# The routed stage's order on GpSimd: a tile's sum and root ahead of the gather for a later tile

## Chip, cores and metric

One core of one Trainium2 chip. The time is that of one execution on the device in microseconds (us); the median of several is given. The engines have their own instruction streams, each worked off in order, and meet through semaphores: PE is TensorE, DVE is VectorE, ACT is ScalarE, POOL is GpSimd, SP is SyncE.

## What is computed

A layer of causal linear attention with an MLP, then a mixture of experts. The change lies in the last part, of which this is the core (x has 4096 tokens of 256 numbers; there are 8 experts with an inner size of 512):

```python
h = x + layernorm(attention_block(layernorm(x)))
t = layernorm(h).reshape(-1, 256)
logits = t @ gate_w
top_id, score = argmax(logits), sigmoid(max(logits))
g = einsum('th,ehi->eti', t * score, rt_gate)
u = einsum('th,ehi->eti', t * score, rt_up)
y = einsum('eti,eih->eth', silu(g) * u, rt_down)
routed = y of each token's own expert
shared = silu(t @ sh_gate) * (t @ sh_up) @ sh_down
out = h + layernorm(shared + routed)
```

## The kernel before

The kernel runs in stages. The attention stage takes 16 steps of 256 tokens and writes h, the normalised rows t and their transposes to scratch tensors in device memory. The shared stage computes the shared expert, while the routing is worked out: each token gets a slot in a table that is sorted by expert, padded to full tiles of 128 rows. The table of row numbers is loaded back to SBUF (`from_i`, `to_i`).

The routed stage, in the last quarter of the time, runs over `NRT` = 39 tiles of 128 slots. A tile belongs to one expert, whose weights lie in SBUF (`ew`). For a tile t the work is:

- GpSimd gathers 128 rows of t from `scratch_xn` into `x2b` (`x_gather`, L493), in a ring of `NXB` = 4 buffers, and 128 rows of h and the shared result from `scratch_hy` into `hh` or `sx` (`hy_gather`, L498), also in a ring of 4. Both are indirect DMAs whose descriptors GpSimd makes.
- PE transposes the rows (L1515), ACT copies them (L698), PE multiplies them with the gate and up weights (L1528), ACT takes the silu (L705), DVE multiplies (L1148), PE transposes the product (L1536), DVE copies it (L1142), PE multiplies with the down weights (L1545).
- DVE adds the shared result (L1161) and takes the statistics (L1163, L1165). GpSimd adds epsilon to the variance (L505, "the sum") and takes the power -1/2 (L507, "the root"), in `r_rsqrt`. DVE normalises (L1171) and adds h (L1176). GpSimd scatters the rows to the output (`out_scatter`, L511).

Every engine has its order written out by hand. In step T PE takes `r_turn(T)` (the transposes of the rows), `r_at(T-2)` (those of the product), `r_gu(T-1)` (gate and up) and `r_dn(T-2)` (down). Steps 4 to 35 run in a hardware loop of four steps a turn; the others are written out. DVE takes, in `r_mid(t)`, `r_sum(t-1)`, `r_att(t)`, `r_act(t+1)` and `r_out(t-1)`, for t from 5 to 36 in a loop of four as well. So DVE's copy `r_att` of a tile stands behind its `r_out` of the tile two before, which waits for GpSimd's root.

GpSimd's part is written out without a loop. Its iteration t takes the x gather of tile t+4 (while there is one), then sum and root of tile t-3, the scatter of tile t-3 and the y gather of tile t+1. The x gather holds until PE has transposed tile t, whose buffer it takes (`r_t`); the scatter holds until DVE has finished its tile (`r_o`).

Of the kernel before, what the change touches and what calls it, by code (L numbers as in the profile page):

```python
# [79 lines left out]
def build(nc, x, ln1s, ln1b, wq, wk, wv, wo, ln2s, ln2b, w1, b1, w2, b2, gw, shg, shu, shd, rtg, rtu, rtd, cst,  # L80
          hy_d, xn_d, xt_d, tab_d, out):
    with ExitStack() as ctx:
# [332 lines left out]
        def _(pool):  # L415
# [74 lines left out]
            def x_gather(t):  # L490
                if t >= NXB:
                    hold(pool, s_["r_t"], t - NXB + 1)
                nc.gpsimd.indirect_dma_start(  # L493
                    out=xs_t[t % NXB], out_offset=None, in_=xn_d,
                    in_offset=bass.IndirectOffsetOnAxis(ap=from_i[:, t:t + 1], axis=0)).then_inc(xs_ld[t % NXB], 16)

            def hy_gather(t):
                nc.gpsimd.indirect_dma_start(  # L498
                    out=hy_t[t % NXB], out_offset=None, in_=hy_d,
                    in_offset=bass.IndirectOffsetOnAxis(ap=from_i[:, t:t + 1], axis=0)).then_inc(hy_ld[t % NXB], 16)  # L500

            def r_rsqrt(t):
                _, mv, ve, r = lns["xn"[t % 2]]
                pool.wait_ge(s_["r_mv"], t + 1)
                nc.gpsimd.tensor_tensor(ve[:, 0:1], mv[:, 0, 1:2], eps_o[:, 0:1], ALU.add).then_inc(s_["r_rs"], 1)  # L505
                pool.wait_ge(s_["r_rs"], 2 * t + 1)
                nc.gpsimd.tensor_tensor(r[:, 0:1], ve[:, 0:1], half[:, 0:1], ALU.pow).then_inc(s_["r_rs"], 1)  # L507

            def out_scatter(t):
                hold(pool, s_["r_o"], t + 1)  # L510
                nc.gpsimd.indirect_dma_start(  # L511
                    out=out, out_offset=bass.IndirectOffsetOnAxis(ap=to_i[:, t:t + 1], axis=0),
                    in_=o_r[t % 2], in_offset=None).then_inc(p_["rst"][t % 2], 16)
# [6 lines left out]
            for t in range(NXB):  # L520
                hy_gather(t)
            for t in range(NRT + 3):
                if t + NXB < NRT:
                    x_gather(t + NXB)
                if t >= 3:
                    r_rsqrt(t - 3)
                    out_scatter(t - 3)
                    if t + 1 < NRT:
                        hy_gather(t + 1)
# [192 lines left out]
        def _(dve):  # L722
# [10 lines left out]
            def mean_var(c, which):  # L733
                bs, mv, _, _ = lns[which]
                hold(dve, c.sem, c.base + c.n)
                for u in range(2):
                    c.did(nc.vector.bn_aggr(mv[:, u, :], bs[:, u, :]))  # L737

            def normalise(c, which, dst, src):

                _, mv, _, r = lns[which]
                for u in range(2):
                    c.did(nc.vector.tensor_scalar(dst[:, u, :], src[:, u, :], mv[:, u, 0:1], r[:, u:u + 1],
                                                  ALU.subtract, ALU.mult))
# [15 lines left out]
            def in_z(c, k, par):  # L760

                dve.wait_ge(s_["rs_x"], 2 * k + 2)
                if late(k, 1):
                    dve.wait_ge(s_["pe_zt"], k)
                _, mv, _, _ = lns["x"]
                for u in range(2):
                    c.did(nc.vector.tensor_scalar(z[:, u, :], xin[par][:, u, :], mv[:, u, 0:1], rz[:, u:u + 1],
                                                  ALU.subtract, ALU.mult))
# [850 lines left out]
```

## Time and profile before

| | |
|---|---|
| median of 3 runs | 970.63 us (967.69 to 972.41) |
| the profiled execution | 971.39 us |
| its span, first to last instruction | 969.6 us |
| granted TensorE clock, mean | 0.984 |
| busy: PE / DVE / ACT / POOL | 93% / 61% / 33% / 37% |
| the chain that ended last: PE / issue / POOL / DVE | 52% / 14% / 12% / 11% |

All times of rows are from one profiled execution and count from the start of its span. A busy time says how long an engine had instructions in work; matmuls overlap, and their ends are modelled, so that the starts are the better measure. "[1.27 <-POOL rs_xz L507]" behind a row means that the engine had been idle for 1.27 us and that this idle time ended with that instruction. "Issue" is time in which nothing that the profile shows was waited for. A row with x8 merges eight instructions of one kind that follow one another.

### The profile page before, as it was taken

What the parts mean: (1) busy time and instruction counts of PE and PEld (TensorE: products, weight loads), DVE (VectorE), ACT (ScalarE), POOL (GpSimd) and SP (SyncE); (2) the same over time, 40 slices, a digit from 0 to 9 for tenths busy, and PEclk for the clock granted to TensorE, in tenths of its full rate; (3) what the DMA queues carried; (4) which work ended last, traced back from release to release, by engine and by line L of the source; (5) the groups of instructions that cost most, each with busy time, mean ns of one, the idle gap of its engine ahead of it and who ended that gap; (6) DMA issues with size and microseconds to landing.
All of it is one profiled execution on the core that took longest, in us unless ns stands there. A gap on an engine that the chain in (4) does not pass through costs nothing.

```text
span 969.6 us, 19644 instructions
## 1 busy us (share of the span) xinstructions
PE 902.5 (93%) x6708; PEld 736.1 (76%) x6709; DVE 586.8 (61%) x1371; ACT 319.0 (33%) x636; POOL 357.6 (37%) x447
## 2 busy tenths in 40 slices
PE   7899999999999999999999789979999999999996
PEld 4688977898789878877987789979976555555553
DVE  6657777677767776777676358225415545544454
ACT  3343433433343344234423345334421111111110
POOL 2124233233323341334132302731025565656643
PEclk9999999999999999999999799989999999999998
DMA  6111413231222122221222224997122222222221
GB/s 182 41 31 34 120 47 74 36 73 47 56 52 63 56 44 64 59 60 32 66 56 56 70 73 124 203 209 226 54 82 72 80 87 81 87 87 87 84 73 39
DMA packets 67708, 76.72 MB, mean 79 GB/s; under 512 B 9873, under 2 KB 53586, under 8 KB 67666
## 3 DMA queue, kind: packets, MB, share of 16 engines
q1 hardware_dynamic: 59106, 55.37, 23.2%
q0 software_dynamic: 7984, 20.53, 7.3%
q8 instruction: 25, 0.41, 0.2%
q10 hardware_dynamic: 576, 0.26, 0.1%
q14 instruction: 17, 0.14, 0.1%
HBM read 45.79 MB, written 21.96 MB: 70 GB/s over the span
## 4 chain that ended last, share of the span: by engine, by line
PE 52%; issue 14%; POOL 12%; DVE 11%; DMA 5%; ACT 3%; SPq 1%; DVEq 0%; ACTq 0%; POOLq 0%
PE bank L1209 10%; PE bank L1211 9%; PE bank L1210 9%; PE bank L1233 6%; DMA x3t<-scratch_xt 4%; PE bank L1258 4%; PE bank L1276 3%; POOL x2b L493 3%; PE bank L1248 3%; PE bank L1528 3%; DVE st L836 2%; PE bank L1284 2%; POOL hh L498 2%; POOL sx L498 1%; DVE xm L1171 1%
## 5 line engine op out<-in xcount | busy, mean ns | idle before, releaser
L1528 PE MATMUL bank<-ew,qt 128*128 x312 | 140.6, 593 | 0.8 <-ACT qt L698 0.6
L836 DVE TENSOR_TENSOR st<-bank,cs 128x512 f32<-128x512 f32 x128 | 82.3, 685 | 37.9 <-PE bank L1233 37.1
L1528 PEld LDWEIGHTS bank<-ew,qt 128*128 128x128 f32 x312 | 56.2, 190 | 57.2 <-issue 57.2
L1209 PE MATMUL bank<-w_hi,ht_hi 128*128 128x256 f32 x256 | 77.9, 304 | 10.7 <-ACT ot L627 10.7
L1209 PE MATMUL bank<-sx_hi,sgu_hi 128*128 128x256 f32 x256 | 75.2, 294 | 12.2 <-DVE act_x L1012 9.7
L1545 PEld LDWEIGHTS bank<-ew,st 128*128 128x128 f32 x312 | 59.4, 193 | 31.1 <-issue 24.5
L452 POOL TENSOR_TENSOR ht_lo<-ht_x,ht_hi 128x512 fp32r<-128x512 f32 x64 | 80.8, 1296 | 1.3 <-ACT ht_hi L621 1.2
L1545 PE MATMUL bank<-ew,st 128*128 x312 | 76.2, 388 | 3.5 <-DVE st L1142 3.5
L1209 PE MATMUL bank<-y2t_hi,w_hi 128*128 128x256 f32 x256 | 77.0, 301 | 1.3 <-DVE y2t_lo L877 1.2
L1210 PE MATMUL bank<-sx_hi,sgu_lo 128*128 128x256 f32 x256 | 74.4, 290 | 0.0
L1211 PE MATMUL bank<-sx_lo,sgu_hi 128*128 128x256 f32 x256 | 74.3, 290 | 0.0
L1210 PE MATMUL bank<-y2t_hi,w_lo 128*128 128x256 f32 x256 | 73.7, 288 | 0.0
L1211 PE MATMUL bank<-y2t_lo,w_hi 128*128 128x256 f32 x256 | 73.6, 287 | 0.0
L1211 PE MATMUL bank<-w_lo,ht_hi 128*128 128x256 f32 x256 | 72.5, 283 | 0.0
L1210 PE MATMUL bank<-w_hi,ht_lo 128*128 128x256 f32 x256 | 72.5, 283 | 0.0
L617 ACT ACTIVATE ht_x<-bank,cols 128x256 f32<-128x256 f32 x128 | 53.6, 470 | 52.9 <-PE bank L1211 52.9
L429 POOL TENSOR_TENSOR ve_a<-mv_a,eps_i 128x2 f32<-128x2 f32 x16 | 3.1, 195 | 181.5 <-DVE mv_a L737 181.5
L511 POOL DMA_INDIRECT out<-xm,vx x39 | 41.2, 1056 | 77.5 <-DVE xm L1176 72.6
L1233 PE MATMUL bank<-qx,kt_hi 64*128 64x512 f32 x256 | 57.2, 443 | 9.9 <-DVE st L836 7.9
L1209 PEld LDWEIGHTS bank<-sx_hi,sgu_hi 128*128 128x128 f32 x256 | 51.2, 200 | 13.4 <-DVE act_x L1012 8.8
L1209 PEld LDWEIGHTS bank<-w_hi,ht_hi 128*128 128x128 f32 x256 | 49.0, 191 | 14.8 <-ACT ot L627 14.8
L1209 PEld LDWEIGHTS bank<-y2t_hi,w_hi 128*128 128x128 f32 x256 | 50.5, 197 | 9.4 <-issue 5.1
(210 smaller groups left out, 2375.1 us busy)
## 6 DMA issues: line engine op xcount, KB each, us to landing
qx<-q_hl SPq DMA_DIRECT2D x124, 64.0 KB, 2.4
xin<-in_L_attn_inputs SPq DMA_DIRECT2D x16, 256.0 KB, 2.8
xr<-in_L_attn_inputs SPq DMA_DIRECT2D x16, 256.0 KB, 3.2
scratch_hy<-hh SPq DMA_DIRECT2D x16, 256.0 KB, 2.2
scratch_xn<-xm SPq DMA_DIRECT2D x16, 256.0 KB, 2.7
scratch_xt<-x3t SPq DMA_DIRECT2D x16, 256.0 KB, 3.1
scratch_hy<-xin SPq DMA_DIRECT2D x16, 256.0 KB, 2.5
ew<-in_L_ffn_rt_gate SPq DMA_DIRECT2D x8, 512.0 KB, 8.9
```

The lines of the kernel that those rows point to most:

```text
L452: nc.gpsimd.tensor_tensor(ht_l[:, n, :], ht_x[:, n, :], ht_h[:, n, :].bitcast(F32), ALU.subtract).then_inc(s_["htl_done"], 1)
L493: nc.gpsimd.indirect_dma_start(out=xs_t[t % NXB], out_offset=None, in_=xn_d, in_offset=bass.IndirectOffsetOnAxis(ap=from_i[:, t:t + 1], ax ...
L511: nc.gpsimd.indirect_dma_start(out=out, out_offset=bass.IndirectOffsetOnAxis(ap=to_i[:, t:t + 1], axis=0), in_=o_r[t % 2], in_offset=None) ...
L617: ins = nc.scalar.activation(ht_x[:, n, :], two((R0, R1, R2, R0)[j])[:, c, :], ACT.Gelu_apprx_tanh, bias=b1_c[:, n:n + 1])
L836: nc.vector.tensor_tensor(st[j % 4][:, :, :], (S0, S1)[j % 2][:, :].rearrange("p (h n) -> p h n", h=G), causal.rearrange("p (a n) -> p a n ...
L1209: mm(dst, a[0], b[0], start=start, stop=False)
L1210: mm(dst, a[1], b[0], start=False, stop=False)
L1211: return mm(dst, a[0], b[1], start=False, stop=stop)
L1233: ins = mm(bk[:, :], part[r, g, tok(u)], qx[r, a, g, u, :, :].rearrange("p h n -> p (h n)"), start=(n == 0), stop=(n == 2))
L1258: ins = mm(o[h * VW:(h + 1) * VW, q * P:(q + 1) * P], vx[:, u, 4 * q + h, :], st[j % 4][:, h, :], start=False, stop=True, skip_group_check ...
L1528: ins = mm(bank[2 * par + a][:, :], xst[par][:, c, :], w[:, c, :], start=(c == 0), stop=(c == KC - 1))
L1545: ins = mm(bank[5][:, 0:D], att_r[par][:, n, :], d[:, n, :], start=(n == 0), stop=(n == I // P - 1))
```

## The change

In GpSimd's part of the routed stage the call `r_rsqrt(t - 3)` (one sum and one root, 128 rows by one number each, with its wait for the statistics) is put ahead of `x_gather(t + NXB)` in the same iteration. Nothing else changes: the same instructions, waits and buffers.

```diff
             for t in range(NRT + 3):
+                if t >= 3:
+                    r_rsqrt(t - 3)
                 if t + NXB < NRT:
                     x_gather(t + NXB)
                 if t >= 3:
-                    r_rsqrt(t - 3)
                     out_scatter(t - 3)
                     if t + 1 < NRT:
                         hy_gather(t + 1)
```

## Rows read from the trace of the kernel before

**Rows 1.** The page's 40 slices of the span: busy tenths of PE and POOL.

```profile
PE   7899999999999999999999789979999999999996
POOL 2124233233323341334132302731025565656643
```

**Rows 2.** Busy by stretch: length, then PE, PEld, DVE, ACT, POOL, clock, DMA share, GB/s.

```profile
757.00:930.00 173.00, 167.37 (x610) 98.58 (x609) 88.49 (x196) 29.41 (x56) 103.45 (x140) 1.00 0.28 84
```

**Rows 3.** The chain of waits from 840 to 870 us: shares by line.

```profile
by line: issue 39.1%; POOL x2b L493 15.8%; POOL hh L498 9.6%; DVE xm L1176 7.3%; POOL sx L498 6.4%; POOL rs_xz L507 5.8%; DVE xm L1171 5.6%; POOL out L511 4.4%; POOL rs_n L507 3.9%; POOL ve_x L505 2.2%; POOL ve_n L505 1.4%; DVEq L1175 0.3%;
```

**Rows 4.** Timeline of POOL and DVE, one turn: start, length, engine, line, operation.

```profile
769.98 0.20 POOL L505 TENSOR_TENSOR ve_x<-mv_x,eps_o 128x1 f32<-128x1 f32 x1
...
770.87 0.41 DVE L1171 TENSOR_SCALAR xm<-xm,mv_x,rs_xz 128x256 f32<-128x256 f32 x1 [1.27 <-POOL rs_xz L507]
...
772.67 1.05 POOL L511 DMA_INDIRECT out<-xm,vx  x1 [1.83 <-DVE xm L1176]
...
772.84 0.69 DVE L1142 COPY st<-bank 128x512 f32<-128x512 f32 x1
774.03 0.97 POOL L498 DMA_INDIRECT sx<-scratch_hy,vx  x1 [0.30 <-issue]
...
775.30 0.95 POOL L493 DMA_INDIRECT x2b<-scratch_xn,vx  x1 [0.30 <-issue]
```

**Rows 5.** Timeline of PE in the routed stage: L1528, and L1545 twice.

```profile
745.98 3.60 PE L1528 MATMUL bank<-ew,qt 128*128 x8
...
751.83 3.60 PE L1528 MATMUL bank<-ew,qt 128*128 x8
...
758.28 3.60 PE L1528 MATMUL bank<-ew,qt 128*128 x8
761.71 1.89 PE L1545 MATMUL bank<-ew,st 128*128 x8
...
764.26 3.60 PE L1528 MATMUL bank<-ew,qt 128*128 x8
...
789.47 3.60 PE L1528 MATMUL bank<-ew,qt 128*128 x8
...
795.36 3.60 PE L1528 MATMUL bank<-ew,qt 128*128 x8
...
926.14 3.60 PE L1528 MATMUL bank<-ew,qt 128*128 x8
929.96 1.99 PE L1545 MATMUL bank<-ew,st 128*128 x8 [0.22 <-DVE st L1142]
...
932.70 3.60 PE L1528 MATMUL bank<-ew,qt 128*128 x8
```

**Rows 6.** Waits of PE from 757 to 930 us: total, times, longest.

```profile
PE bank L1515 <- issue: 3.6, 7, 0.6
PE bank L1545 <- DVE st L1142: 1.6, 7, 0.4
```

**Rows 7.** Timeline of the shared stage: a scatter beside a DVE subtraction.

```profile
601.44 0.69 DVE L998 TENSOR_TENSOR sx_lo<-x3t,sx_hi 128x512 fp32r<-128x512 f32 x1 [0.58 <-ACT sx_hi L538]
601.59 1.38 POOL L481 DMA_INDIRECT scratch_tab<-vx,slot  x1 [0.30 <-issue]
```

**Rows 8.** Timeline: silu (ACT L705) and product (DVE L1148) of two tiles.

```profile
749.80 0.69 ACT L705 ACTIVATE z<-bank,vx 128x512 f32<-128x512 f32 x1 [3.60 <-PE bank L1528]
...
750.52 0.75 DVE L1148 SCALAR_TENSOR_TENSOR xin<-bank,vx,z 128x512 f32<-128x512 f32 x1 [1.93 <-ACT z L705]
...
762.10 0.69 ACT L705 ACTIVATE z<-bank,vx 128x512 f32<-128x512 f32 x1 [3.60 <-PE bank L1528]
...
762.96 0.75 DVE L1148 SCALAR_TENSOR_TENSOR xin<-bank,vx,z 128x512 f32<-128x512 f32 x1 [1.90 <-ACT z L705]
```

**Rows 9.** The chain of waits from 925 us to the end: shares by line.

```profile
by line: PE bank L1528 31.1%; PE bank L1545 24.0%; issue 5.9%; PE bank L1536 4.8%; DVE st L1142 3.1%; DVE xm L1161 2.9%; DVE xm L1171 2.8%; POOLq L82 2.8%; POOL x2b L493 2.1%; DVE bs_x L1163 2.0%; PE bank L1515 1.9%; ACT x L705 1.5%; DVE xi
```

**Rows 10.** Timeline of POOL: the scatter of tile 35.

```profile
953.76 1.06 POOL L511 DMA_INDIRECT out<-xm,vx  x1 [4.84 <-issue]
```

## The prediction

> **What bounds the kernel now.** I read the page's 40 slices first. TensorE is busy nine tenths or more in nearly all of them, while GpSimd rises to five or six tenths in the last nine [rows 1]. That alone would say that TensorE bounds the routed stage and that GpSimd's order is worth nothing. The busy time by stretch brings the first doubt: of 173.00 us of that stage PE is busy 167.37, at the full granted clock, so 5.63 us are open, and GpSimd shows 103.45 [rows 2].
>
> The second view is the chain of waits for the middle of the stage. PE isn't in it at all: it is made of the x gather L493, the y gather L498, the root L507, DVE's L1171 and L1176, the scatter L511, and short steps called issue between them [rows 3]. So GpSimd and two DVE instructions form a closed loop, one turn for each tile. The timeline of the two engines gives its length from one sum (L505) to the next: 2.69 us from the sum's start at 769.98 to the scatter's at 772.67 (within it L1171 starts at 770.87, as soon as the root is there), scatter 1.05, 0.31 open, y gather 0.97, 0.30 open, x gather 0.95, and 0.02 to the next sum: 6.29 [rows 4].
>
> The third view is TensorE's timeline, by the starts of the gate and up matmuls L1528, eight for each tile. From tile 7 at 758.28 to tile 35 at 932.70 are 28 turns in 174.42 us, 6.23 each: GpSimd's turn, less 0.06. Ahead of that place PE was still living on a lead, with 5.85 between starts (745.98, 751.83) and 6.45 at the head of its own loop of four tiles (751.83 to 758.28) [rows 5]. PE hardly shows the bound as idle time, since it has work queued that fills most of a turn. It shows as seven waits of L1545 for DVE's copy L1142 (1.6 us together) and seven pauses ahead of L1515 (3.6 us) [rows 6].
>
> **The change part by part.** Nothing is removed or added: in iterations 3 to 34 the pair L505, L507 of tile t-3 goes ahead of the x gather of tile t+4. From iteration 35 on there is no x gather and the order is what it was.
>
> *The pair moves forward by one gather.* It was queued behind the gather's 0.95 and the 0.30 ahead of it [rows 4]. The statistics it waits for are ready long before: on DVE they come just ahead of the copy L1142, and the copy that stands behind the next pair's statistics starts at 772.84, 3.4 us before that pair is reached (775.30 + 0.95 = 776.25) [rows 4]. So the pair follows the y gather at once, and 1.25 us go from its start.
>
> *The x gather moves into a gap.* From the start of L1171 to that of the scatter GpSimd has 1.80 us in which it only waits for DVE. A gather needs 0.30 + 0.95 = 1.25 of them, so it costs nothing there. At the old distance from pair to scatter the new turn is 6.23 - 1.25 = 4.98. Least it is 0.89 (the pair, 769.98 to 770.87) + 1.25 + 0.30 + 1.05 + 0.31 + 0.97 + 0.02 = 4.79, the scatter right behind the gather. For the most I take two things that this stage doesn't show. A gather beside L1176: the nearest row is a scatter of the record stage (L481), which took 1.38 beside a DVE subtraction with two SBUF inputs (L998), against 0.95 to 0.97 of the gathers here, while DVE's own instruction took its 0.69 [rows 7]; that is 0.43 on the gather at most. And the hand-overs between L1171, L1176 and the scatter, 1.80 less some 0.84 of DVE's work, 0.96, might come only after the gather, in place of 0.30: 0.66 more. Then 4.79 + 0.43 + 0.66 = 5.88. I take 4.98, from the rows of this stage. All of them lie below 5.89, the shortest interval of the next bound that I use, so GpSimd stops being the bound whichever holds.
>
> The Trainium skill has a rule here that speaks against the change: SBUF — State Buffer, section "SBUF: two separate sides", says that VectorE and GpSimd share a port pair as an exclusive lock, that a VectorE instruction with two SBUF inputs can contend for it, and that a GpSimd DMA can't write its descriptors while it is locked out. The long scatter of [rows 7] agrees, with GpSimd as the one that waits; what would follow with VectorE as the one that waits is rival 4.
>
> *What the gather brings along.* It holds for the transpose of tile t (`r_t`). PE makes that ahead of the gate matmuls of tile t-1, long before the statistics of tile t-3 are wanted by anyone, so it is done. Behind it on GpSimd's queue stand now the scatter of t-3 and the y gather of t+1. The rows it loads are wanted by PE four tiles later, some 24 us; under 2 us of delay is hidden.
>
> *What is late next.* TensorE's intervals once GpSimd is out of the way. Two sets of rows disagree here. Ahead of the stall an interval is 5.85. Inside the stage, where no wait for L1142 shows, they are 5.98 (758.28 to 764.26) and 5.89 (789.47 to 795.36) [rows 5]. The longer ones come from a second loop, without GpSimd: gate matmuls at 758.28, ACT's silu L705 3.82 behind their start, DVE's L1148 0.86 behind that and 0.75 long, and, after PE's transposes L1536 which wait for it, the next gate matmuls 0.55 behind its end: 5.98 in all [rows 5, 8]. In the first tiles L1148 comes only 0.72 behind the silu (749.80 to 750.52) [rows 8]. Those tiles' DVE instructions stand ahead of DVE's loop, and the others in it, so I take the values from inside the loop: 5.98, 5.89 and 5.98 for three intervals. For the fourth, with the head of PE's loop, I take 6.45, the one undisturbed row, six times. The seventh leaves PE's loop: 926.14 to 932.70 is 6.56, of which 0.39 is the late L1142 (L1545 started at 929.96, 3.82 behind L1528; without a stall it is 3.43, as 758.28 to 761.71), so 6.17 [rows 5].
>
> *The sum.* With the change the 28 intervals take 7 x (5.98 + 5.89 + 5.98) + 6 x 6.45 + 6.17 = 124.95 + 38.70 + 6.17 = 169.82, where 174.42 are taken now. The gain is 4.60 us. Nothing ahead of 758.28 changes, since PE had its lead there. Behind 932.70 the order is the old one and the chain is on PE and DVE [rows 9]; it is shifted as a whole. The profiled execution took 971.39 us, so 966.8 against it. The median of the runs is 970.63, 0.76 lower, which makes the forecast **966.0**.
>
> DVE must hand over L1142 in time for this. Its L1171, L1176, L1161, the two statistics and the copy take from 770.87 to 773.53, 2.66 us [rows 4]. Behind the end of L1148 at 5.43 that is 8.1, or 2.1 behind the next gate matmuls, and L1545 starts 3.43 behind those, with its first weight load 0.43 ahead. So some 0.9 us are in hand.
>
> **The rivals.** (1) *The forecast*: the loop of PE, ACT and DVE is the next bound: 966.0, between 964.5 and 967.4. The upper end has the head of PE's loop at 6.68 rather than 6.45, as if half of each 0.5 us pause ahead of L1515 [rows 6] stayed on top: 6 x 0.23 = 1.4. The lower end has L1148's 0.86 half way back to 0.72: 21 x 0.07 = 1.5. Chance 0.56.
>
> (2) *TensorE's own queue is the bound*, at the 5.85 of the early tiles, because the 0.14 on L1148 came from the late GpSimd. Then 21 x 5.85 + 6 x 6.45 + 5.85 = 167.40, a gain of 7.0: 963.6. For it, the first interval in [rows 5]; against it, 758.28 to 764.26 is 5.98 already and without a stall. Chance 0.15.
>
> (3) *No change that counts*: the wait moves. The pauses at the head of PE's loop stay as they are, and only the 1.6 us of waits for L1142 come back, or the new turn is at its 5.88 or above and takes the stall's place: gain 0 to 2, so 968.6 to 970.6. For it, PE is busy 167.37 of 173.00 already. Chance 0.24.
>
> (4) *Slower*: L1171 or L1176 waits for the gather, which now starts just as DVE does. If DVE is shut out for the gather's 0.95 and its stretch of 0.43, L1142 comes 1.38 later. It decides once that passes the 0.9 in hand: L1545 is then 0.48 late at each tile, 5.98 + 0.48 = 6.46 in place of 6.23, and 28 x 0.23 = 6.4 us are lost: 977.0. Against it, DVE's instruction in [rows 7] kept its length. Chance 0.05.
>
> **How the numbers follow.** The likeliest case gives 966.0. The range takes in case 2 and most of case 3: 963.0 to 969.8. About 0.5% is what a measurement of this kernel can tell from no change, so the line is at 965.8, right beside the forecast. Faster gets half less of case 1 and nearly all of case 2: 0.42. Slower is case 4 with little off it, 0.04. The rest, 0.54, is within.
>
> **What would show it.** On GpSimd the pair follows the y gather at once, the x gather lies between root and scatter, and the scatter starts 1.7 to 2.0 behind the root. The chain in the middle of the stage runs over PE, ACT's silu and L1148. DVE's wait ahead of L1171 (1.27 at 770.87 [rows 4]) falls to near nothing, the seven waits of L1545 for L1142 vanish, and the gate matmuls are 5.98, 5.89, 5.98 and 6.45 apart. Wrong would be a chain that still runs through L511 and L507, an L1171 or L1176 longer than now, or four intervals that still add up to 24.9. One thing could mislead: the scatter of tile 35 comes after 4.84 us that the profile puts down to issue [rows 10], some 2 more than its neighbours. If such a pause fell in the last three tiles instead, up to 2 us would be lost there.

## The result, and the profile after

| | before | after |
|---|---|---|
| median of 20 runs | 969.86 us | 961.7 us |
| ratio to before, 95% interval | | 0.9908 (0.9889 to 0.9926) |
| span of the profiled execution | 969.6 us | 961.7 us |
| tile 7's to tile 35's gate matmuls | 174.42 us | 166.08 us |

By the ratio the kernel is 0.92% faster, about 8.9 us, with 7.2 to 10.8 us as the interval; the medians differ by 8.2. One run of the changed kernel, 969.98 us, was in the slower of two states that the chip shows and is left out of the ratio. The forecast was 4.6 us, and the time lies 1.3 us below the range. Lines of kernel.py from 523 on are one or more higher in the changed kernel: L1529 is the old L1528, L1546 the old L1545, L1516 the old L1515, L1149 the old L1148, L1143 the old L1142, L1172 and L1177 the old L1171 and L1176.

The busy time by stretch (stretch, its length, then PE, PEld, DVE, ACT, POOL, clock, DMA share, GB/s) answers to [rows 2]:

```profile
757.00:926.00 169.00, 169.00 (x632) 104.07 (x631) 87.74 (x199) 30.88 (x58) 106.35 (x143) 1.00 0.30 89
```

PE has no open time left, where it had 5.63 us. The chain of waits from 835 to 850 us, by line, answers to [rows 3]: GpSimd, ACT and DVE have gone from it.

```profile
by line: PE bank L1529 54.4%; PE bank L1546 33.1%; PE bank L1537 11.3%; PE bank L1516 4.4%
```

The timeline of DVE and GpSimd over one tile answers to [rows 4]:

```profile
814.60 0.69 DVE L1143 COPY st<-bank 128x512 f32<-128x512 f32 x1
...
816.71 0.20 POOL L505 TENSOR_TENSOR ve_x<-mv_x,eps_o 128x1 f32<-128x1 f32 x1
...
817.75 1.00 POOL L493 DMA_INDIRECT x2b<-scratch_xn,vx  x1 [0.19 <-issue]
...
818.63 0.40 DVE L1172 TENSOR_SCALAR xm<-xm,mv_x,rs_xz 128x256 f32<-128x256 f32 x1
...
819.16 0.42 DVE L1177 TENSOR_TENSOR xm<-xm,sx 128x256 f32<-128x256 f32 x1
...
820.40 1.01 POOL L511 DMA_INDIRECT out<-xm,vx  x1 [1.65 <-DVE xm L1177]
```

The gather lies between root and scatter, and ends 0.4 us ahead of L1177. DVE no longer waits for the root (no idle time stands behind L1172). GpSimd now waits for DVE, 1.65 us even after the gather.

PE's timeline, by the starts of the gate matmuls, answers to [rows 5]:

```profile
754.03 3.60 PE L1529 MATMUL bank<-ew,qt 128*128 x8
...
759.94 3.60 PE L1529 MATMUL bank<-ew,qt 128*128 x8
...
765.92 3.60 PE L1529 MATMUL bank<-ew,qt 128*128 x8
...
771.82 3.60 PE L1529 MATMUL bank<-ew,qt 128*128 x8
...
777.79 3.60 PE L1529 MATMUL bank<-ew,qt 128*128 x8
783.68 3.60 PE L1529 MATMUL bank<-ew,qt 128*128 x8
...
926.02 3.60 PE L1529 MATMUL bank<-ew,qt 128*128 x8
```

The first and the last are tiles 6 and 35. The intervals are 5.91, 5.98, 5.90, 5.97, 5.89, and so on in turns of 5.97 and 5.89, 5.93 in the mean. The interval with the head of PE's loop, 6.45 in [rows 5] (751.83 to 758.28), is 5.91 here (754.03 to 759.94). None of the pauses of [rows 6] is left.

**Where the time went.** Tile 7 to 35: 174.42 - 166.08 = 8.34. Tile 6 to 7: 6.45 - 5.91 = 0.54. Together 8.88 us; tiles 0 to 6 and 35 to 38 take the same time in both, to 0.01 us. That this is the ratio's 8.9 to a tenth is luck, as the interval is far wider. The two profiled spans differ by 7.9, with two things beside: the stage began 2.2 us later in the profiled execution of after (first gate matmuls at 719.00, not 716.79), and from tile 35's gate matmuls to the end it took 1.2 us less. The second comes from the very last matmuls, 1.6 us shorter, of which 0.4 is lost again behind them, where GpSimd's last pair waits for a scatter; the row of before, then that of after:

```profile
958.54 3.61 PE L1545 MATMUL bank<-ew,st 128*128 x8 [1.92 <-DVE st L1142]
```

```profile
951.85 1.99 PE L1546 MATMUL bank<-ew,st 128*128 x8 [1.92 <-DVE st L1143]
```

Eight matmuls took 3.61 us after an idle time of 1.92 in one execution and 1.99 in the other, after the same idle time. The granted clock from 956 to 962 us was 0.73 in before, a mix of its two levels, and 1.00, the full 2.4 GHz, from 950 to 955 in after. It doesn't belong to the change: a kernel timed below with the old length of turn has 1.99 too (the one with the gather behind the scatter), two with the change have 3.37 and 3.44 (one and two statistics more on DVE), and two executions of another kernel have 1.99 and 3.11.

### The profile page after: what moved, and what is told of

Read it like the earlier page. It is cut to its first block, busy times and chain, and to the rows that moved or that the text cites. A ratio compares the mean times of both kernels' runs of the same rounds, so it can differ in the third digit from the quotient of the medians.

```text
span 961.7 us, 19644 instructions
## 1 busy us (share of the span) xinstructions
PE 899.7 (94%) x6708; PEld 739.3 (77%) x6709; DVE 584.3 (61%) x1371; ACT 318.9 (33%) x636; POOL 358.5 (37%) x447
## 4 chain that ended last, share of the span: by engine, by line
PE 73%; DVE 9%; issue 7%; DMA 4%; ACT 3%; POOL 2%; SPq 1%; DVEq 0%; ACTq 0%; POOLq 0%
PE bank L1529 14%; PE bank L1210 11%; PE bank L1212 10%; PE bank L1211 10%; PE bank L1546 7%; PE bank L1234 6%; PE bank L1259 4%; PE bank L1277 3%; PE bank L1249 3%; DMA x3t<-scratch_xt 2%; DVE st L837 2%; PE bank L1537 2%; PE bank L1285 2%; PE bank L1414 1%; ACT ot L628 1%
## 5 line engine op out<-in xcount | busy, mean ns | idle before, releaser
L1529 PE MATMUL bank<-ew,qt 128*128 x312 | 140.6, 594 | 0.8 <-ACT qt L699 0.6
L1529 PEld LDWEIGHTS bank<-ew,qt 128*128 128x128 f32 x312 | 56.3, 191 | 57.2 <-issue 57.2
L1546 PEld LDWEIGHTS bank<-ew,st 128*128 128x128 f32 x312 | 59.3, 190 | 26.3 <-issue 20.3
L1546 PE MATMUL bank<-ew,st 128*128 x312 | 73.8, 380 | 1.9 <-DVE st L1143 1.9
L511 POOL DMA_INDIRECT out<-xm,vx x39 | 39.7, 1018 | 71.2 <-DVE xm L1177 66.3
```

Source lines behind the costliest of these rows:

```text
L511: nc.gpsimd.indirect_dma_start(out=out, out_offset=bass.IndirectOffsetOnAxis(ap=to_i[:, t:t + 1], axis=0), in_=o_r[t % 2], in_offset=None) ...
L1529: ins = mm(bank[2 * par + a][:, :], xst[par][:, c, :], w[:, c, :], start=(c == 0), stop=(c == KC - 1))
L1546: ins = mm(bank[5][:, 0:D], att_r[par][:, n, :], d[:, n, :], start=(n == 0), stop=(n == I // P - 1))
```

## The experiments

Each ratio is to the kernel before, timed on the same chip as the run. The chips differ: the kernel before has medians of 975.35, 967.71 and 972.47 us beside the three groups of runs. To compare a ratio with a time that was expected, take it times 969.86 us.

### What in the edit counts: the pair's place or the gather's

Against the changed kernel: the pair stays ahead of the gather, but the gather goes behind the scatter, out of the gap.

```diff
                 if t >= 3:
                     r_rsqrt(t - 3)
+                    out_scatter(t - 3)
                 if t + NXB < NRT:
                     x_gather(t + NXB)
                 if t >= 3:
-                    out_scatter(t - 3)
```

> Sum and root stay ahead, but the x gather goes behind the scatter, so it no longer lies in the gap between root and scatter. Theory (what counts is that the gather fills the gap, which takes 1.25 us off GpSimd's turn): the turn is as long as in the kernel before, 6.2 us a tile, and the time is 969 to 971. Rival (it is the earlier start of the pair that counts): 961 to 963.

Measured: ratio 1.0023 to the kernel before (0.9988 to 1.0057). GpSimd's timeline for one turn:

```profile
799.57 1.06 POOL L511 DMA_INDIRECT out<-xm,vx  x1 [1.83 <-DVE xm L1177]
800.93 0.97 POOL L493 DMA_INDIRECT x2b<-scratch_xn,vx  x1 [0.30 <-issue]
802.21 0.95 POOL L498 DMA_INDIRECT sx<-scratch_hy,vx  x1 [0.30 <-issue]
803.18 0.20 POOL L505 TENSOR_TENSOR ve_n<-mv_n,eps_o 128x1 f32<-128x1 f32 x1
803.46 0.57 POOL L507 TENSOR_TENSOR rs_n<-ve_n,half 128x1 f32<-128x1 f32 x1
805.76 1.06 POOL L511 DMA_INDIRECT out<-xm,vx  x1 [1.73 <-DVE xm L1177]
```

The turn is 6.19 here, and tile 7's to tile 35's gate matmuls take 174.46 us, as before (174.42). The order of pair and gather is worth nothing by itself; all of the gain is that GpSimd's wait for DVE holds a gather.

### What the heads of PE's loop cost, in the kernel before and in the changed one

PE's loop of the routed stage written out, in each of the two kernels:

```diff
-            with pe.Fori(1, NRT // NXB) as i:
+            for i in range(1, NRT // NXB):
                 for n in range(NXB):
                     r_step(NXB * i + n, i, n)
```

> The kernel before, with PE's loop of the routed stage written out, so that it has no loop head. Theory (GpSimd's loop sets 6.23 us a tile, the pauses at the head lie inside that): the pauses of 0.5 us ahead of L1515 vanish, the intervals of four tiles still add up to 24.9, the time is 969 to 971. Rival (the heads are a cost of their own, 7 x 0.5 us): 965.5 to 967.

Measured: ratio 0.9975 (0.9950 to 1.0001), no difference that is clear of the runs' spread. From tile 3's gate matmuls to tile 38's the profiled executions take 216.52 us and, before, 216.38. The intervals of four tiles from tile 11 on are 5.97, 6.13, 6.40 and 6.45, together 24.95, against 24.92. PE's waits of the stage (757 to 930 us) show no pause ahead of L1515 any more, and more time in the waits for the copy, 2.2 us where it was 1.6:

```profile
PE bank L1545 <- DVE st L1142: 2.2, 6, 0.6
```

So in the kernel before the pauses of [rows 6] cost nothing beyond GpSimd's turn; they lay inside it.

> The changed kernel, with PE's loop of the routed stage written out. Theory (with an early L1142 PE's sequencer is far enough ahead that the head of its loop is hidden): the interval stays 5.93, the time is within 1 us of the changed kernel's, 961 to 963. Rival (heads still cost something, as the forecast had it): 2 to 4 us less, 958 to 960.

Measured: ratio 0.9882 (0.9832 to 0.9933) from four runs, where the changed kernel has 0.9908. That is 958.4 us, which lies with the rival, but its interval holds both. The profile decides: tile 6 to 7 is 5.91, and the rest go in turns of 5.97 and 5.89, exactly as with the loop. In the changed kernel the heads are hidden wholly.

### A late copy shows at the loop head

Those two runs leave the question of why the head showed at tile 6 to 7 in the kernel before, ahead of GpSimd's stall, where I had read PE as undisturbed. The row that I hadn't read is PE's weight load there. Timeline of the kernel before:

```profile
754.22 0.69 DVE L1142 COPY st<-bank 128x512 f32<-128x512 f32 x1
755.06 1.69 PEld L1545 LDWEIGHTS bank<-ew,st 128*128 128x128 f32 x8 [0.46 <-issue]
755.26 1.89 PE L1545 MATMUL bank<-ew,st 128*128 x8
...
757.59 0.41 PE L1515 MATMUL bank<-cs,x2b 128*128 128x128 f32 x2 [0.44 <-issue]
```

And the same place in the changed kernel:

```profile
755.39 0.69 DVE L1143 COPY st<-bank 128x512 f32<-128x512 f32 x1
...
757.04 0.19 PEld L1546 LDWEIGHTS bank<-ew,st 128*128 128x128 f32 x1 [0.24 <-issue]
...
757.47 1.89 PE L1546 MATMUL bank<-ew,st 128*128 x8
...
759.20 0.38 PE L1516 MATMUL bank<-cs,x2b 128*128 128x128 f32 x2
```

In the kernel before the copy ended at 754.91, 3.08 behind the gate matmuls (751.83), and the first weight load, normally 3.01 behind them, came at 3.23. The down matmuls themselves were on time, 3.43 behind. Yet a pause of 0.44 followed them, at the head of the loop. In the changed kernel the copy ended 2.05 behind, and there was no pause. The theory: PE's sequencer waits for the copy; released early, it gets through the loop head while the matmuls it has issued still run; released late, it has no lead left, and the head shows. To test it I made the copy late in the changed kernel, by N statistics instructions on constants between `r_sum` and `r_att`, with N of 1, 2 or 3 (their buffer and semaphore are left out here).

```diff
                 r_sum(t - 1, i, n)
+                if late(t, 2):
+                    dve.wait_ge(spare_s, N * (t - 1))
+                for j in range(N):
+                    nc.vector.bn_stats(spare_st[:, j, :], cs[:, 0:2 * P]).then_inc(spare_s, 1)
                 r_att(t, 1 - n % 2)
```

> The changed kernel, with one more statistics instruction (0.43 us, on constants) on DVE ahead of the copy L1142 in each tile. In the changed kernel the copy ends 1.9 us behind the gate matmuls' start, 2.2 at the tile ahead of PE's loop head, and the weight load that waits for it is due at 3.0. Both theories: the copy is still early, no change, 961 to 963.

> Two of them, 0.9 us. The copy ends at 2.8 behind the gate matmuls, and at 3.05 in the tile ahead of PE's loop head. Theory (a late copy takes PE's sequencer its lead, and then the loop head shows): L1545 starts on time or within 0.1, yet a pause of 0.4 to 0.5 us comes ahead of L1515 at each loop head, 3 to 4 us in all: 964.5 to 966.5. Rival (a late copy costs only what L1545 starts later): within 1 us of the changed kernel, 961 to 963.

> Three of them, 1.35 us. The copy ends at 3.3, in one tile of four at 3.5, so that L1545 starts 0 to 0.2 late. Theory (lost lead): the pauses at the loop heads are there in full, 0.5 us seven times, and the lateness itself makes up to 3 us more: 965 to 969. Rival (lateness alone): 0.2 us in one tile of four, 962 to 964.

Measured, with one, two and three: ratios 0.9894 (0.9836 to 0.9952), 0.9930 (0.9904 to 0.9957) and 0.9972 (0.9942 to 1.0002). With two, 963.1 us, the timing can't tell the theory from the rival; the profiles can. From tile 7 on the interval at the loop head was 5.91, 6.29 and 6.50 in the mean; the others stayed at 5.97 and 5.89, but for 6.04 with three where PE leaves the loop. (In these kernels the added lines move the numbers: L1535 is the gate matmul, L1552 the down matmul, L1145 the copy, L1522 the transpose of the rows.) Timeline with three, at a head:

```profile
845.55 3.60 PE L1535 MATMUL bank<-ew,qt 128*128 x8
...
848.02 0.67 DVE L1145 COPY st<-bank 128x512 f32<-128x512 f32 x1
848.85 1.62 PEld L1552 LDWEIGHTS bank<-ew,st 128*128 128x128 f32 x8 [0.53 <-issue]
...
848.98 1.89 PE L1552 MATMUL bank<-ew,st 128*128 x8
...
851.38 0.41 PE L1522 MATMUL bank<-cs,x2b 128*128 128x128 f32 x2 [0.50 <-issue]
```

The copy ended 3.14 behind the gate matmuls, the down matmuls started 3.43 behind them, on time, and PE paused for 0.50 us at the head. With two of them the copy ended 2.93 behind, and the pause was 0.26 to 0.29. The pause isn't the whole cost, which is what the interval grows by over 5.89: 0.40 with two and 0.61 with three, and in the kernel before, at tile 6 to 7, 6.45 - 5.91 = 0.54. The added instructions took some 0.36 each when several stood together, not 0.43, so the copy was earlier than I had expected, and the lateness beside the heads that I allowed for didn't come. The rival, that a late copy costs only what the matmuls start later, is refuted: they started on time.

One number orders the heads of these kernels and of the kernel before. Where the copy is late, the transposes behind a head start 2.66 to 2.70 us behind its end: at 5.61 for 2.93, 5.82 for 3.14, and in the kernel before at 5.76 for 3.08 and 6.33 for 3.66. On time they would start at 5.16. So a head wants the copy by about 2.5, half a microsecond ahead of the weight load (3.01), and what it comes later than that is lost nearly in full.

The last kernel of this group has three of them and PE's loop written out as above.

> Three of them, and PE's loop written out. Theory (lost lead shows at the loop head): without a head nothing shows, so it lies 3 to 4 us under the kernel with three of them and PE's loop: 961.5 to 965. Rival (lateness alone, the head costs nothing by itself): the same as with PE's loop, within 1 us.

Measured: ratio 0.9913 (0.9883 to 0.9943), 0.6% below the one with the loop. In the profiled executions the gate matmuls of tiles 0 to 38 take 225.15 us, with the loop 229.64. The copy is just as late, and the same place is:

```profile
843.87 3.60 PE L1535 MATMUL bank<-ew,qt 128*128 x8
...
846.34 0.67 DVE L1145 COPY st<-bank 128x512 f32<-128x512 f32 x1
847.16 1.63 PEld L1552 LDWEIGHTS bank<-ew,st 128*128 128x128 f32 x8 [0.52 <-issue]
847.31 1.89 PE L1552 MATMUL bank<-ew,st 128*128 x8
...
849.05 0.41 PE L1522 MATMUL bank<-cs,x2b 128*128 128x128 f32 x2
```

The copy ends 3.14 behind, as with the loop, and no pause follows. At this lateness it takes both, the late copy and the loop head. But a late copy can show a little without a head too. In the kernel before, inside PE's loop but away from its head (gate matmuls at 795.36, [rows 5]), it ended 3.10 behind:

```profile
797.77 0.69 DVE L1142 COPY st<-bank 128x512 f32<-128x512 f32 x1
...
798.79 1.89 PE L1545 MATMUL bank<-ew,st 128*128 x8
800.75 0.41 PE L1515 MATMUL bank<-cs,x2b 128*128 128x128 f32 x2
...
801.43 3.60 PE L1528 MATMUL bank<-ew,qt 128*128 x8
```

L1545 is on time, L1515 starts at 5.39, 2.29 behind the copy's end, and not at 5.16, and the interval is 6.07 and not 5.97. So the way from the copy to the transposes is some 0.4 us longer at a head than in the loop's other steps, and 0.6 longer than written out (5.18 for 3.14). That is shown. In the kernel's text PE's sequencer has two things to do on this way that leave no row: the two register loads at the start of each step, for the tiles' experts, and at a head the loop's branch. That the time goes there, and that it is the sequencer's lead that is lost, is the reading that fits, as no row shows the sequencer's own place.

### How much GpSimd has in hand

One or two more roots on constants ahead of each pair in the changed kernel:

```diff
                 if t >= 3:
+                    for j in range(N):
+                        nc.gpsimd.tensor_tensor(spare_p[:, j:j + 1], cs[:, C_ONES:C_ONES + 1], half[:, 0:1], ALU.pow)
                     r_rsqrt(t - 3)
```

> The changed kernel, with one more root (0.57 us, on constants) on GpSimd ahead of each pair. GpSimd's turn has 5.0 us of work in 5.93, and the root is ready 1.07 ahead of the L1171 that takes it. Theory (GpSimd has about 1 us in hand): no change, 961 to 963, intervals 5.97 and 5.89. Rival (the turn was near its limit): longer intervals, over 964.

> Two more roots, 1.28 us with their gaps, so that GpSimd's turn is 6.25 to 6.3. Theory: GpSimd is the bound again, four intervals add up to about 25 with the pauses at the head of PE's loop, and the time is that of the kernel before or 1 to 2 us above, 970 to 973. Rival (the wait is made up elsewhere): under 966.

Measured with one: ratio 0.9933 (0.9902 to 0.9964), intervals 5.97 and 5.89 up to tile 37, so no change in the stage. With two: 0.9966 (0.9938 to 0.9995), and at the loop heads 6.20 to 6.37, 24.1 for four tiles. I had expected about 25 and 970 to 973 us; it is 966.6. The timeline with two, over one turn (L526 is the added root, L494, L506, L508 and L512 are the old L493, L505, L507 and L511, L1175 and L1180 the old L1171 and L1176):

```profile
800.89 1.10 POOL L526 TENSOR_TENSOR spare_p<-cs,half 128x1 f32<-128x1 f32 x2
...
801.97 0.18 POOL L506 TENSOR_TENSOR ve_n<-mv_n,eps_o 128x1 f32<-128x1 f32 x1
802.23 0.55 POOL L508 TENSOR_TENSOR rs_n<-ve_n,half 128x1 f32<-128x1 f32 x1
802.81 0.46 DVE L1175 TENSOR_SCALAR xm<-xm,mv_n,rs_n 128x256 f32<-128x256 f32 x1 [0.36 <-POOL rs_n L508]
802.95 1.02 POOL L494 DMA_INDIRECT x2b<-scratch_xn,vx  x1 [0.17 <-issue]
803.31 0.42 DVE L1180 TENSOR_TENSOR xm<-xm,sx 128x256 f32<-128x256 f32 x1
...
804.55 1.01 POOL L512 DMA_INDIRECT out<-xm,vx  x1 [0.58 <-issue]
...
806.87 1.10 POOL L526 TENSOR_TENSOR spare_p<-cs,half 128x1 f32<-128x1 f32 x2
```

My 6.25 to 6.3 for this turn was too long: it is 5.98 here and 6.07 in the next, as the added roots take 1.08 and not 1.28. DVE's L1175 waits for the root (0.36), as in the kernel before, so that GpSimd's loop is the bound again, but by 6.02 and not by the 6.25 expected. That makes the changed kernel's own least turn 6.02 - 1.08 = 4.94, for which I had taken 4.98. The scatter follows the root, which ends at 802.78, by 1.77, as it did in the kernel before, with a gather in between: the gather does cost nothing. GpSimd has about 1 us in hand (5.93 - 4.94), as the theory said, and once the root is late the copy is too, and the heads of PE's loop show first. Nothing was added on DVE here, and still the transposes start 2.68 to 2.70 behind the end of the copy at each head: it is the copy's lateness that counts, not how it was made.

### A version beyond both

In the changed kernel, DVE's loop of the stage written out:

```diff
-            with dve.Fori(1, NRT // NXB) as i:
+            for i in range(1, NRT // NXB):
                 for n in range(NXB):
                     r_mid(NXB * i + n + 1, i, 2 * i + n // 2, n)
```

> The changed kernel, with DVE's loop of the routed stage written out, so that L1148's column of the table is a fixed address. Theory (the 0.14 us that L1148 starts later behind the silu comes from DVE's loop): it starts 0.72 behind the silu in every tile, the gate matmuls are 5.81 to 5.85 apart and not 5.89 to 5.97, and the time is 2 to 4 us under the changed kernel's: 958 to 960. Rival (the 0.14 has another cause, the state of the stage): the intervals stay at 5.93 and the time at 961 to 963.

Measured: ratio 0.9864 (0.9815 to 0.9913). Silu and product of one tile:

```profile
831.08 0.69 ACT L706 ACTIVATE z<-bank,vx 128x512 f32<-128x512 f32 x1 [3.60 <-PE bank L1529]
831.80 0.75 DVE L1149 SCALAR_TENSOR_TENSOR xin<-bank,vx,z 128x512 f32<-128x512 f32 x1 [2.67 <-ACT z L706]
```

L1149 starts 0.72 behind the silu, as in the first tiles of [rows 8], and all intervals from tile 1 to tile 37 are 5.81 to 5.85. So the 0.13 to 0.14 does come from DVE's loop, and it was on the path. The same kernel once more, beside the changed kernel as it is:

> The changed kernel as it is, beside the next one on the same chip. Ratio to the kernel before 0.989 to 0.993. Its last matmuls L1545 show whether their 1.99 us, against 3.61 in the kernel before, belongs to the change (1.99 again) or is the clock's chance (either).

> The changed kernel with DVE's loop of the routed stage written out, as a version for use. Its intervals are 5.83 in place of 5.93, 31 times 0.1 = 3 us less than the changed kernel, ratio to the kernel before 0.985 to 0.989. Rival (a part of it is lost elsewhere, in fetching a longer program): equal to the changed kernel within 1 us.

Measured: 0.9891 (0.9852 to 0.9930) for the changed kernel and 0.9872 (0.9836 to 0.9908) for the other, medians 960.62 and 957.97. The intervals of the stage, 5.93 and 5.83, are plain in the profiles and add up to 3 us; the timed ratios overlap, so no run shows the 3 us in the time itself. The changed kernel's last matmuls took 1.99 us again, behind an idle time of 1.91. Those of the other, in its second execution:

```profile
951.56 3.11 PE L1546 MATMUL bank<-ew,st 128*128 x8 [2.04 <-DVE st L1143]
```

Its first execution had 1.99 there. That is why the difference at the end is put down to the clock and not to the change.

## Why the prediction was wrong

- **GpSimd's closed loop bounds the stage before.** Right. With the gather outside the gap the turn and the time are those of before.
- **The gather costs nothing in the gap, the turn falls to 4.98.** Right in size: 4.94 by the kernel with two more roots. The gather took 1.00 beside DVE's L1149 and L1172, 0.05 more than before, where I had allowed for 0.43. [Rows 7], from which the 0.43 came, doesn't stand for its stage: of five scatters L481 beside an L998, two took 1.76 and 1.38 (at 597.00 and 601.59) and three took 0.96 (at 608.33, 623.95 and 636.63). The scatter doesn't follow the root by 1.7 to 2.0, as I had written, but by 2.8: GpSimd is no longer late, so DVE's L1149 sets when L1172 starts.
- **The next bound is the loop of PE, silu and L1148.** Right: 5.97 and 5.89 are what three of my four intervals had, and with 0.13 off L1148 the intervals went to 5.83.
- **The fourth interval, with the head of PE's loop, is 6.45.** This is the step that failed. I called 751.83 to 758.28 "the one undisturbed row", because no wait of PE for DVE stood there. It was disturbed: the copy was at 3.08, late enough to hold the weight load by 0.2, and not late enough to move a matmul. My own rows held the sign: the pause of 0.44 in it (at 757.59) is one of the seven of [rows 6]. Undisturbed, that interval is 5.89 to 5.91. The forecast of 169.82 us for 28 intervals is 3.74 too long, nearly all by this: six heads at 0.56 too much, 0.27 on the seventh interval, which leaves PE's loop, and 0.11 from rounding. The 0.9 us in hand for the copy were reckoned to its weight load; the copy did come 1.92 to 2.35 behind the gate matmuls (2.1 was expected), but a head wants it by 2.5, so that only some 0.15 was in hand there.
- **Nothing ahead of 758.28 changes.** Wrong for the same reason: 0.54 us of tile 6 to 7. With it, 4.60 + 3.74 + 0.54 = 8.88 us.
- **The rivals.** The second (PE's own queue at 5.85) gave 7.0 and is refuted for this kernel, as its intervals stay at 5.93. It kept the heads at 6.45 too, so that even it fell short: one misread row stood in all the sums, and the range could not reach. The third rested on pauses that would stay; they left with their cause. The fourth, VectorE as the loser of the shared port, didn't occur: L1172 and L1177 took 0.40 and 0.42. There the gather ended ahead of L1177. With two more roots it lies over the whole of L1180, which adds two SBUF inputs, in all 28 turns from 757 to 926 us, and L1180 took 0.42 to 0.43 and the gather 1.01 to 1.02: neither shut the other out, though L1175, beside which the gather starts, took 0.47 and not 0.41. By the rule of the Trainium skill (SBUF — State Buffer, section "SBUF: two separate sides") the contention of a VectorE instruction with two SBUF inputs is only with a GpSimd operation that reads SBUF, and this trace shows none with the gather.
- **What would show it.** The list was right on the pair, the gather, DVE's wait and the seven waits for the copy, and wrong on the 6.45, on the scatter's distance, and on the chain. The chain is on PE alone; ACT and L1149 aren't in it, though the kernel without DVE's loop shows that they set 0.1 us of each tile. PE's transposes wait for L1149 by their weight loads, 14 times, 2.4 us in all:

```profile
PEld bank L1537 <- DVE xin L1149: 2.4, 14, 0.2
```

## What to carry to other kernels

An engine that is busy for 60% of a stage can bound it, when its instructions and another engine's wait for each other in a ring; then look for its longest wait in the ring and put independent work of the same queue there. And before a row is taken as an engine's own pace, look at whether its sequencer had its lead: a late semaphore that moves no matmul can still make the next loop head, or whatever else the sequencer must do by itself, cost time. The matmul rows don't tell this, and the weight load tells it only in part: with two more roots it was on time (3.00) at three heads that cost 0.31 to 0.32. What tells it is the end of the instruction that is waited for, set beside the start of the first instruction behind the head.

## What the runs showed that I had not expected

- The head of PE's loop cost nothing when the copy ended 2.05 us behind the gate matmuls, 0.40 at 2.93, 0.54 at 3.08 and 0.61 at 3.14, while the down matmuls started at 3.43 to 3.44 in all four. The transposes behind it started 2.66 to 2.70 behind the end of a late copy, whether DVE or GpSimd had made it late.
- A gather's descriptors on GpSimd over a VectorE addition with two SBUF inputs: 28 times, and neither was held (0.42 and 1.02 us).
- Inside DVE's hardware loop L1148, whose scalar column is addressed by the loop's register, starts 0.84 to 0.87 us behind the silu; written out, 0.72. Which of the two, the loop or the register's address, makes the 0.13 wasn't told apart.
- The last eight matmuls took between 1.99 and 3.61 us after an idle time of 1.9 to 2.05 us, and 1.99 and 3.11 in two executions of one kernel. What decides it stays open.
